# Down projection of a gated feed-forward: plain product against Strassen's seven products

### What does this kernel compute?

```python
w_gu = _dequant(qweight_gu, qzeros_gu, scales_gu, g_idx_gu)      # [1024, 2*2752]
inter = jnp.einsum('bsh,hf->bsf', xn, w_gu)
gate, up = (inter[..., :INTER], inter[..., INTER:])              # INTER = 2752
h = jax.nn.silu(gate) * up
w_d = _dequant(qweight_down, qzeros_down, scales_down, g_idx_down)
ffn = jnp.einsum('bsf,fh->bsh', h, w_d)                          # the down projection
out = x + attention(xn) * silu(ffn)
```

### What does the change do?

The inner tiles 0 to 15 of the down projection are taken two at a time, and the token tiles too. With A the hidden activations (rows: token tile n1 or n2; columns: even or odd inner tile) and B the down weights (rows: even or odd inner tile; columns: left or right half), Strassen's seven products of sums of A and B replace the eight plain ones. The inner tiles 16 to 21 stay plain (`rest`). Five of the seven B operands are sums of weight blocks: 8 pairs of inner tiles by 5 are 40 "items" of 128 x 512. The first 20 are formed in the last gate/up units on VectorE, ScalarE and GpSimd, the other 20 by VectorE (ScalarE rounds) beside the output products; each goes to DRAM (`ws_d`) and comes back as a block. All 16 output products now run before the first down product, and their results go through DRAM. In each of the 8 pairs of token tiles VectorE, ScalarE and GpSimd form five sums of A into a ring of three (`sum_tiles`, `sum_high`, `sum_low`), and VectorE adds the products up in SBUF (`add`). The diff, cut to its core:

```diff
+SUMS = 5
+PLAIN = 2 * PAIRS
+BLOCK = PAIRS * BANK
...
+                    if i in (3, 7):
+                        tail(act, R * m + r, i // 4 + 1)
...
+                    if i in (2, 6):
+                        tail(dve, R * m + r, i // 4 + 1)
...
                 hidden(*at(m, r, -1, R))
+                tail(pool, R * m + r, 1)
                 low(m, r, 1)
                 lows(m, r, 1)
+                tail(pool, R * m + r, 2)
                 low(m, r, 2)
                 lows(m, r, 3)
+                tail(pool, R * m + r, 3)
                 low(m, r, 3)
                 lows(m, r, 5)
                 tables(m, r)
+                tail(pool, R * m + r, 4)
             steps(step)
...
+        C11, C12, C21, C22 = range(4)
+        B_M3, B_M6, B_M1, B_M7, B_M4, B_M2, B_M5 = range(SUMS + 2)
+        ITEM_0 = LAST - 19
+        BESIDE = ITEMS // 2
+        EARLY = 14
+        FREED = {B_M6: [(0, 1)], B_M7: [(1, 1)], B_M4: [(1, 0), (0, 0)]}
...
+        def of_item(g):
+            kind = g % SUMS
+            first = {B_M3: (0, 1), B_M6: (0, 0), B_M1: (0, 0), B_M7: (1, 0), B_M4: (1, 0)}[kind]
+            second = {B_M3: (1, 1), B_M6: (0, 1), B_M1: (1, 1), B_M7: (1, 1), B_M4: (0, 0)}[kind]
+            return first, second, ALU.subtract if kind in (B_M3, B_M4) else ALU.add
+        def item_at(h):
+            g = (2 * h + 2) // 3
+            return g if 0 <= g < BESIDE and 3 * g // 2 == h else None
+        def items(n):
+            if not 1 <= n <= TT - 2:
+                return range(0)
+            return range(BESIDE + BESIDE * (n - 1) // (TT - 2), BESIDE + BESIDE * n // (TT - 2))
...
+        def of_sum(q):
+            p, kind = q // SUMS, q % SUMS
+            n1, n2 = 2 * p, 2 * p + 1
+            first = [(n1, 0), (n1, 0), (n1, 1), (n2, 0), (n2, 0)][kind]
+            second = [(n2, 1), (n1, 1), (n2, 1), (n1, 0), (n2, 1)][kind]
+            return first, second, ALU.subtract if kind in (2, 3) else ALU.add
+        def tiles(h, at_block):
+            n, e = at_block
+            return hT[n % 3][:, h, 0:PLAIN, :].rearrange("p (i e) k -> p i e k", e=2)[:, :, e, :]
...
+        def sync_tail(sp, k, spot):
+            h = 2 * (k - ITEM_0)
+            if k == ITEM_0 - 1:
+                tiles_stored(sp, PLAIN)
+                for block in [(0, 1), (1, 1), (0, 0), (1, 0)]:
+                    load_source(sp, 0, block)
+            store_item(sp, item_at(h - 2))
+            store_item(sp, item_at(h - 1))
+            for g in (item_at(h), item_at(h + 1)):
+                if g is not None and g % SUMS in FREED:
+                    sp.wait_ge(bt_done, g + 1)
+                    sp.wait_ge(bu_done, g + 1)
+                    for block in FREED[g % SUMS]:
+                        load_source(sp, g // SUMS + 1, block)
...
-            def down(u, half, j):
-                src, cols = wd_of(j)[1], slice(half * BANK, (half + 1) * BANK)
-                if j == FTILES - 1:
-                    for hp in range(2):
-                        last = pe.matmul(dn_ps[u][:, half, :], hT[:, u, hp, j, :], src[:, cols], start=False,
-                                         stop=(hp == 1))
-                    last.then_inc(dn_ready, 1)
-                    return
-                for k, (hp, wp) in enumerate([(0, 0), (0, 1), (1, 0)]):
-                    pe.matmul(dn_ps[u][:, half, :], hT[:, u, hp, j, :], src[:, wp, cols],
-                              start=(j == 0 and k == 0), stop=False)
...
+            def rest(n, half, to, first, final):
+                cols, h = slice(half * BANK, (half + 1) * BANK), hT[n % 3]
+                for j in range(FTILES - 1 - PLAIN):
+                    for k, (hp, wp) in enumerate([(0, 0), (0, 1), (1, 0)]):
+                        pe.matmul(to, h[:, hp, PLAIN + j, :], wk[:, wp, j, cols],
+                                  start=(first and j == 0 and k == 0), stop=False)
+                for hp in range(2):
+                    last = pe.matmul(to, h[:, hp, FTILES - 1, :], wd_c[:, cols], start=False,
+                                     stop=(final and hp == 1))
+                return last
+            def product(to, stationary, kind, first=True, final=True):
+                for i in range(PAIRS):
+                    for k, (hp, wp) in enumerate([(0, 0), (0, 1), (1, 0)]):
+                        last = pe.matmul(to, stationary(hp, i), blocks[kind][:, wp, i, :],
+                                         start=(first and i == 0 and k == 0),
+                                         stop=(final and i == PAIRS - 1 and k == 2))
+                last.then_inc(m_done, 1)
...
+            def pair(p):
+                n1, n2, e, q = 2 * p, 2 * p + 1, 5 * p, SUMS * p
+                pe.wait_ge(ht_loaded[n1 % 3], 48 * (n1 // 3 + 1))
+                if p >= 1:
+                    pe.wait_ge(added, 10 * (p - 1) + 5)
+                rest(n1, 0, c_ps[C11], True, False)
+                rest(n1, 1, c_ps[C12], True, True).then_inc(k_done, 1)
+                if p == 0:
+                    pe.wait_ge(block_loaded[B_M3], 32)
+                free(e)
+                product(m_bank(e), lambda hp, i: hT[n1 % 3][:, hp, 2 * i, :], B_M3)
+                if p == 0:
+                    pe.wait_ge(block_loaded[B_M1], 32)
+                free(e + 1)
+                product(m_bank(e + 1), summed(q), B_M1)
+                if p == 0:
+                    pe.wait_ge(block_loaded[B_M5], 32)
+                free(e + 2)
+                product(m_bank(e + 2), summed(q + 1), B_M5)
+                if p == 0:
+                    pe.wait_ge(block_loaded[B_M7], 16)
+                product(c_ps[C11], summed(q + 2), B_M7, first=False)
+                if p == 0:
+                    pe.wait_ge(block_loaded[B_M6], 16)
+                else:
+                    pe.wait_ge(added, 10 * p)
+                product(c_ps[C22], summed(q + 3), B_M6, final=False)
+                if p == 0:
+                    pe.wait_ge(block_loaded[B_M4], 16)
+                pe.wait_ge(ht_loaded[n2 % 3], 48 * (n2 // 3 + 1))
+                free(e + 3)
+                product(m_bank(e + 3), lambda hp, i: hT[n2 % 3][:, hp, 2 * i + 1, :], B_M4)
+                if p == 0:
+                    pe.wait_ge(block_loaded[B_M2], 32)
+                free(e + 4)
+                product(m_bank(e + 4), summed(q + 4), B_M2)
+                rest(n2, 0, c_ps[C21], True, True).then_inc(k_done, 1)
+                rest(n2, 1, c_ps[C22], False, True).then_inc(k_done, 1)
+            for n in range(3):
+                project(n)
             units_done(pe)
+            for n in range(3, TT):
...
+            for p in range(DP):
+                pair(p)
...
+            def sum_high(q):
+                if q >= SUMS * DP:
+                    return
+                act.wait_ge(comb_step, 3 * (q + 1))
+                if q >= 3:
+                    act.wait_ge(m_done, sums_used(q - 3))
+                act.activation(ring[:, q % 3, 0, :, :], t[:, :, :], ACT.Copy).then_inc(comb_hi, 1)
...
+            def own_sum(g):
+                first, second, op = of_item(g)
+                operands(dve, g)
+                dve.wait_ge(bl_done, g - 1)
+                dve.tensor_tensor(bt[g % 2], quarter(0, first), quarter(0, second), op).then_inc(own_step, 1)
+                dve.wait_ge(own_step, 2 * (g - BESIDE) + 1)
+                dve.tensor_tensor(bt[g % 2], bt[g % 2], quarter(1, first), ALU.add).then_inc(own_step, 1)
+                dve.wait_ge(own_step, 2 * (g - BESIDE) + 2)
+                dve.tensor_tensor(bt[g % 2], bt[g % 2], quarter(1, second), op).then_inc(bsum_done, 1)
+            def own_low(g):
+                dve.wait_ge(bh_done, g + 1)
+                dve.wait_ge(bsum_done, g + 1)
+                dve.tensor_tensor(place(g)[:, 1, :], bt[g % 2], place(g)[:, 0, :], ALU.subtract).then_inc(bl_done, 1)
+            def sum_tiles(q):
+                if q >= SUMS * DP:
+                    return
+                first, second, op = of_sum(q)
+                for n in (first[0], second[0]):
+                    dve.wait_ge(ht_loaded[n % 3], 48 * (n // 3 + 1))
+                if q >= 1:
+                    dve.wait_ge(comb_lo, q)
+                dve.tensor_tensor(t[:, :, :], tiles(0, first), tiles(0, second), op).then_inc(comb_step, 1)
+                dve.wait_ge(comb_step, 3 * q + 1)
+                dve.tensor_tensor(t[:, :, :], t[:, :, :], tiles(1, first), ALU.add).then_inc(comb_step, 1)
+                dve.wait_ge(comb_step, 3 * q + 2)
+                dve.tensor_tensor(t[:, :, :], t[:, :, :], tiles(1, second), op).then_inc(comb_step, 1)
...
+            def pair(p):
+                q, n1, n2 = SUMS * p, 2 * p, 2 * p + 1
+                dve.wait_ge(m_done, 7 * p + 2)
+                dve.wait_ge(copied, 4 * p + 3)
+                add(p, 1, C22, of_m(p, 1), ALU.add)
+                sum_tiles(q + 3)
+                dve.wait_ge(m_done, 7 * p + 3)
+                add(p, 2, C11, of_m(p, 2), ALU.subtract)
```

(243 more changed lines are left out.)

358 lines of the change are left out of this document (181 added, 177 removed).

### What does the profiler show before the change?

One profiled execution on the slowest core, in us unless ns is written; L12 is line 12 of the kernel. 1 busy time (PEld: TensorE's weight loads), 2 busy tenths in 40 slices (PEclk: granted clock), 3 DMA queues, 4 the chain that ended last, 5 costly groups with the idle time before them and its releaser, 6 DMA issues.

```text
span 2240.9 us, 38593 instructions
## 1 busy us (share of the span) xinstructions
PE 2220.2 (99%) x15048; PEld 1125.2 (50%) x15048; DVE 1221.9 (55%) x1951; ACT 930.6 (42%) x1806; POOL 1200.0 (54%) x1318
## 2 busy tenths in 40 slices
PE   7999999999999999999999999999999999999999
PEld 4555545555555555555555555444444444444444
DVE  5677677777777777777777763345312211112100
ACT  4333156666666666666666665332201000000000
POOL 4855588887887888788888876333301101001000
PEclk9999999999999999999999999999999999999999
DMA  7344212443424433334443233533273222313120
GB/s 208 97 105 100 50 33 57 72 76 55 67 59 81 72 67 59 67 62 72 76 61 61 66 53 61 94 103 92 81 295 127 100 91 77 113 64 127 45 89 19
DMA packets 266666, 188.03 MB, mean 84 GB/s; under 512 B 189728, under 2 KB 236318, under 8 KB 264052
## 3 DMA queue, kind: packets, MB, share of 16 engines
q1 hardware_dynamic: 266484, 185.56, 34.8%
HBM read 113.47 MB, written 71.90 MB: 83 GB/s over the span
## 4 chain that ended last, share of the span: by engine, by line
PE 98%; ACT 1%; DVE 0%; issue 0%; POOL 0%; DMA 0%; DVEq 0%; ACTq 0%; POOLq 0%
PE gu_ps L1174 39%; PE dn_ps L1731 19%; PE qk_ps L722 9%; PE out_ps L1717 7%; PE mx_ps L1071 6%; PE sc_ps L1115 6%; PE o_ps L1137 4%; PE v_ps L705 2%; PE o_ps L1141 2%; PE sz_ps L1084 2%; PE sz_ps L1089 1%; PE dn_ps L1726 1%; PE tr_ps L691 1%; ACT L1223 0%; POOL xl L412 0%
## 5 line engine op out<-in xcount | busy, mean ns | idle before, releaser
L1174 PE MATMUL gu_ps<-xT,wg 128*128 128x512 f16 x4128 | 983.6, 378 | 0.0
L1505 POOL TENSOR_TENSOR room<-room 128x1152 f16<-128x1152 f32 x256 | 539.5, 2107 | 40.3 <-ACT room L1223 26.4
L1174 PEld LDWEIGHTS gu_ps<-xT,wg 128*128 128x128 f16 x4128 | 367.8, 97 | 377.2 <-issue 0.7
L1223 ACT ACTIVATE room<-sc_ps 128x512 f32<-128x512 f32 (+3 forms) x768 | 349.3, 489 | 368.7 <-PE sc_ps L1115 365.0
L1731 PE MATMUL dn_ps<-xT,hT_in 128*128 128x512 f16 x1536 | 336.2, 379 | 0.0
L1899 POOL TENSOR_TENSOR room<-room 128x512 f32<-128x512 f32 x30 | 51.2, 1710 | 530.0 <-DVE room L1859 530.0
L1859 DVE TENSOR_TENSOR room<-room 128x512 f32<-128x512 f32 x32 | 23.9, 752 | 415.6 <-ACT room L1793 415.5
L1731 PEld LDWEIGHTS dn_ps<-xT,hT_in 128*128 128x128 f16 x1536 | 150.3, 98 | 181.2
L1500 POOL TENSOR_SCALAR_AFFINE_SELECT room<-room 128x128 f32<-128x128 f32 x512 | 144.8, 299 | 140.4 <-ACT room L1223 140.4
L1350 DVE TENSOR_REDUCE shift<-mx_ps 128x2 f16<-128x1024 f32 (+3 forms) x256 | 212.8, 831 | 8.8
L722 PE MATMUL qk_ps<-xT,w 128*128 128x512 f16 x960 | 212.8, 379 | 0.0
(11 more groups left out here) (124 smaller groups left out, 2551.6 us busy)
## 6 DMA issues: line engine op xcount, KB each, us to landing
hidden_scratch<-hT SPq DMA_DIRECT2D x84, 256.0 KB, 3.0
hT_in<-hidden_scratch SPq DMA_DIRECT2D x16, 1344.0 KB, 6.0
o_scratch<-room SPq DMA_DIRECT2D x64, 260.0 KB, 10.4
room<-o_scratch SPq DMA_DIRECT2D x16, 1040.0 KB, 8.1
arena<-q_scratch SPq DMA_DIRECT2D x48, 256.0 KB, 3.8
stock<-in_qw_d SPq DMA_DIRECT2D x42, 256.0 KB
down_scratch<-wd SPq DMA_DIRECT2D x84, 128.0 KB, 2.8
xin<-in_x SPq DMA_DIRECT2D x16, 512.0 KB, 4.6
```

Of the source, the lines that this page charges most:

```text
L1174: last = pe.matmul(to[:, :], wg[:, u, wp, s, cols], xT[:, xp, s, tokens], start=(s == 0 and k == 0), stop=(s == KT - 1 and k == 2))
L1223: act.activation(probs[:, r % 2, START[t] + c:START[t] + e], sc_ps[n % SC_BANKS][:, 0:e - c], ACT.Exp, scale=float(1.0 / np.sqrt(HD))).the ...
L1505: pool.tensor_tensor(p_lo[:, r % 2, c], probs[:, r % 2, c], p_hi[:, r % 2, c], ALU.subtract).then_inc(lo_done, 1)
```

### How long did it take before?

| | value |
|---|---|
| median of 3 runs | 2243.07 us (2242.91 to 2243.14) |
| profiled execution, its own time | 2242.64 us |
| profiled execution, span | 2240.9 us |
| TensorE busy | 2220.2 us, 99% of the span |
| VectorE, ScalarE, GpSimd busy | 1221.9, 930.6, 1200.0 us |
| chain of waits, share on TensorE | 98% |
| of the chain: gate/up product; down products; output products | 39%; 19% and 1%; 7% |
| granted TensorE clock | 1.00 |

### Faster or slower?

The edit saved 1.7% of the run time.

The kernel after the change takes 2203.84 us (median of 4, 2203.76 to 2204.33) against 2242.99 us before: 39.15 us less, ratio 0.9826 with a 95% interval of 0.9809 to 0.9843. The profiled execution took 2204.33 us, its span is 2202.6 us.

The account below looks back on a forecast made before the run. TensorE's matmul count was taken to bound the kernel: 2243.1 - 42.0 (fewer matmuls) + 1.5 (waits) + 1.0 (end) + 0.5 (first weights) = 2204.1 us. Predicted 2204 us, 2200 to 2217 in 8 cases of 10.

Parts of the forecast that it names:

- TensorE bounds the changed stage throughout: Wherever the change acts, TensorE holds 98% of the chain of waits, so the count of matmuls decides.
- The saving: Down projection: 236 matmuls instead of 260 per pair of token tiles, 192 fewer over eight pairs, 42.0 us.
- The pace of 0.219 us: Time of one 128x512 matmul on TensorE, taken as 336.2 / 1536 us.
- Beside an output product: Output products: VectorE busy about 10.2 of 10.5 us with weight sums added, called tight; 1.5 us of waits allowed.
- In gate/up no loss was forecast: Gate/up units: VectorE and GpSimd were said to have room for 1.33 weight sums a unit.
- The added work: Weight sums in each gate/up unit: some 2 us more on VectorE and 3 us on GpSimd.
- The 0.5 us for the first pair's weights: Start of the pairs: the first pair may wait 0.5 us for weights.
- The end: End of the kernel: one more add before the gate, with issue 1 us.
- The room of the activation sums: Pairs: five sums of 8.0 us need 40 of the pair's 51.7 us.
- the closest sum, the fourth: Pairs: it starts when the second product ends and has 10.5 us for 8.8 us with one add; it holds.
- The named way to the other side: Pairs: SBUF contention makes activation sums 12 us, a pair 60 us, the kernel 2270 us; chance of slower 0.09.

### Why was the prediction right?

The main cause of the 39 us is the number of matmuls. 236 instead of 260 for each of eight pairs of token tiles is 192 fewer, and the stretch from the first output product to the last matmul became 614.81 - 573.38 = 41.43 us shorter, which is 192 x 0.2158. With an eighth product put back in every pair and all else left, the kernel took 2245.5 us, 2.7 us more than before the change.

- The forecast that TensorE bounds the changed stage throughout, and that the added work stays off its path there, held: TensorE showed no wait after its first output product at 1623 us, with VectorE busy 41 us of 50 beside the output products and 57 of 100 in the pairs.
- The saving was put at 42.0 us and is 41.4. The pace of 0.219 us was a group's busy time over its count; the pace in a run of matmuls is 0.216.
- Beside an output product VectorE was forecast busy 10.2 us of 10.5, and 1.5 us of waits of TensorE were allowed. VectorE was busy about 8.6 us of 10.4 (41.3 of 50), and TensorE never waited. The multiplication by the reciprocal sums, 2.0 us before, took 1.3 us; GpSimd is idle in this stage now and was not before, which would explain it, but no run tested it.
- In gate/up no loss was forecast, and the output products start 1.8 us later. This step missed. Counted from a matmul ahead of the first weight sum, the stretch took 217.39 us against 216.22 before, and 216.22 again when GpSimd's part of the weight sums was cut to 8 columns with VectorE's kept: 1.2 us are GpSimd's part. The other 0.6 us was there ahead of the first sum, and its cause is open. A count of idle time missed that GpSimd's longer presence draws out VectorE's instructions: one 256-wide shift went from 0.42 to 0.94 us in the mean, and each of sixteen ended 0.14 to 0.16 us behind the end of an operation of GpSimd. The added work was put too low as well: 2 us on VectorE and 3 on GpSimd for each unit of some 11 us would be 9 and 14 us in 50, and it was 15.4 and 18.3.
- The 0.5 us for the first pair's weights did not occur: its first matmul follows the last output product at once.
- The end got 1.35 us longer against 1.0 forecast. After the last matmul VectorE now does the last add and the first half's multiplication and addition of x ahead of the second half's, five operations in a row; before, the first half was done long since, and one pass of ScalarE and two of VectorE were left.
- The total met the forecast, 2203.8 against 2204.1 us, partly by luck: 1.5 us of waits that did not come (output products) and 1.8 us that did (gate/up) nearly cancel.
- The room of the activation sums was judged too generously, though it sufficed. The forecast compared 5 x 8 = 40 us of sums with the pair's 51.7 us. The sums are shorter, 7.1 us each, but they lie in a longer loop: four sums, first tile's multiplication, x added, a single-buffered load (5.4 us in the kernel with one extra pass), second tile's multiplication and addition, a store of 3.0 us, the copy into the freed accumulator, then the next fourth sum. Behind the copy into the freed accumulator ScalarE waited 2.7 to 3.5 us for TensorE's next product in six of seven passages from pair to pair, so the loop is about 48 us long, an estimate, against 50.9 us of matmuls. The real margin is some 3 us a pair, not 11.7. With one, two and three extra VectorE passes of 1.25 us in every sum the kernel took 2223.5, 2269.9 and 2318.6 us, and a pair 54.0, 60.0 and 66.3 us.
- The look at the closest sum, the fourth, with 10.5 us for 8.8, gave a lead of 1.7 us, and 1.8 to 2.0 were measured. But a lead is not a margin: one pass of 1.25 us, less than the lead, cost 20 us in all when every sum had it. The named way to the other side (sums of 12 us) would have been costlier than its 2270 us: sums of 10.9 us gave 2318.6.

### What carries over to other kernels?

Where TensorE bounds a stage, matmuls taken away are worth their full pace as long as the engines that pay for them keep up. Whether they do is not a sum of busy times: follow the loop from one round's last operation through every buffer it frees, DMAs included, to the next round's first, and compare its length with TensorE's round. To measure that margin, look in the fast kernel for how long the loop's last link waits for TensorE, and lengthen one link in two or three doses; the slope says how many times the link stands in the loop. Read the chain of waits at each dose, since a longer link can move the loop to another path: here it held four sums and a load at the smallest dose, and five sums and no load at the larger two.

### What did the runs show of the hardware?

A loop that is only a little too long costs more than its excess, because TensorE's clock fell after some of its waits. With one extra VectorE pass in every activation sum the granted clock was 0.98 from 1900 to 2100 us, and TensorE waited 14.4 us in seven waits of 0.9 to 2.9 us. After waits of 2.2, 2.9 and 2.5 us the next 24 matmuls took 7.0, 6.6 and 7.0 us; after the other four (0.9, 2.5, 0.9 and 2.6 us) they took 5.3 us, as in the kernel without the pass. So the length of the wait alone does not tell which it will be. Two of them in the timeline of TensorE:

```profile
1978.10 6.61 PE L1898 MATMUL dn_ps<-room,xT 128*128 128x512 f16 x24 [2.88 <-POOL xT L2248]
...
2032.96 5.34 PE L1898 MATMUL dn_ps<-room,xT 128*128 128x512 f16 x24 [2.49 <-POOL xT L2248]
```

The group of 384 matmuls that holds them took 89.9 us instead of 84.2 (columns: shapes, count, busy us, mean ns, idle before):

```profile
L1898 PE MATMUL dn_ps<-room,xT 128*128 128x512 f16 x384 | 89.9, 393 | 14.4 <-POOL xT L2248 14.4
```

So 14.4 us of waits became 20 us of time: 4.6 us more are the slow matmuls, and about 1 us is the part of a last matmul, 0.16 us at each wait, that otherwise overlaps the next one. With three extra passes TensorE waited 97 us, and the same group took 100.2 us.
